# A layer-norm stage moved ahead of its gather, the last node stage split around the last edge stage, and two ReLU halves given to ScalarE

## The chip, the cores and the metric

One core of one Trainium2 chip. The metric is the device time of one execution in microseconds (us).

## The reference, cut to what matters

100,000 nodes and 25,000 edges with 64 features go through four graph layers; each layer gathers rows by `src`, sums messages by `dst` (sorted), and ends in a residual and a layer norm. All arithmetic is in float32.

```python
def gcn_conv(x, W, b, src, dst, n):            # layer 0, twice with a relu between
    h = x @ W
    loop = jnp.arange(n, dtype=src.dtype)
    s = jnp.concatenate([src, loop])
    d = jnp.concatenate([dst, loop])
    deg = jax.ops.segment_sum(jnp.ones_like(d, dtype=h.dtype), d, num_segments=n)
    dinv = jnp.where(deg > 0, jax.lax.rsqrt(deg), 0.0)
    norm = dinv[s] * dinv[d]
    msg = h[s] * norm[:, None]
    out = jax.ops.segment_sum(msg, d, num_segments=n)
    return out + b
...
x = _layernorm(x + _L0_gnn_ref(x, edge_index, L0_gnn_W1, ...), axis=-1)
x = _layernorm(x + _L1_gnn_ref(x, edge_attr_64, src, dst, ...), axis=-1)   # gated messages, batch norm
x = _layernorm(x + _L2_gnn_ref(x, edge_index, L2_gnn_W, ...), axis=-1)     # sum, linear, batch norm, relu
x = _layernorm(x + _L3_gnn_ref(x, edge_index, edge_weight1, ...), axis=-1) # weighted, two rounds, sigmoid
```

## The kernel before

The work runs in stages, one after the other: edge stages over 25 blocks of 1,000 edges (the names e0 to e8, d1, and h0, h1, hd) and node stages over 100 chunks of 1,000 nodes (node0, node1, node2). A value is a tile of 128 partitions by 500 columns, two halves of 500 nodes or edges with 64 features each; four slots of buffers and of PSUM banks are in flight. GpSimd gathers rows for edges by 200 indirect transfers of 125 rows a pass: two passes of the input (xs, xd), then five passes (ov0 to ov4), each of which starts when the edge stage ahead of it (e0, e1, e3, e5, e7) has stored its table. The stage order is e0, node0, e1, d1, e2, e3, e4, node1, e5, h0, h1, hd, e6, e6s, e7, node2, e8; while ov0 is gathered node0 runs, under ov1 d1, under ov2 e4 and node1, under ov3 h0 to e6, and under ov4 node2. At the end node2 writes all node rows of the output, and GpSimd then overwrites the rows of destination nodes with the rows that e8 left, by 200 indirect transfers straight from the row buffer on the chip. In the second source stage (e1) and the destination chain (d1) the first product has two halves in two banks; ScalarE rectifies one and VectorE the other.

Of the kernel before, what the change touches and what calls it, by code (L numbers as in the profile page):

```python
# [7 lines left out]
I32 = mybir.dt.int32  # L8
# [6 lines left out]
TILE = 125  # L15
# [4 lines left out]
NODE2_EARLY = 32  # L20
# [4 lines left out]
EPS = 1e-5  # L25

# [146 lines left out]
def gnn(nc, xt, x, src_in, dstp, ea_in, ea_tiles, ew, w1, w2, w2t, b1, b2, wf, bf, g1, be1, g2, be2,  # L173
# [19 lines left out]
    EA_S = dram("ea_sorted", EDGES + 2, D)  # L193
    EA_T = dram("ea_tiles", BLOCKS, ROWP, 512)

    ctx = ExitStack()
    with ctx:
# [45 lines left out]
        def buffers(names, rows=()):  # L243
# [8 lines left out]
            for k, entry in enumerate(names):  # L252
                for name in entry.split():
# [8 lines left out]
        carry = sb("carry", [128, 1])  # L262
        row_var = sb("row_var", [TILE, 4, TILES])
# [29 lines left out]
        P_node0 = Phase(sems, NODE_CHUNKS, {"hid": 1, "relu0": 1, "relu1": 1, **LN}, {"ld": 1, "st": 1})  # L293
        P_e1 = Phase(sems, BLOCKS, {"tr": 1, "vec": 3, "hid": 1, "relu0": 1, "relu1": 1, "g": 1, "msg": 1, "scan": 4,
                                    "row": 1, "evrow": 1}, {"ld": 2, "lf": 2, "st": 3})
        P_d1 = Phase(sems, BLOCKS, {"tr": 1, "evd": 1, "vec": 3, "hid": 1, "relu0": 1, "relu1": 1, "g": 1, "sum": 4, **LN},
                     {"ld": 2, "lf": 3, "st": 2})
# [8 lines left out]
        P_h0 = Phase(sems, BLOCKS, {"hid": 1, "relu0": 1, "relu1": 1, **LN}, {"ld": 1, "st": 1})  # L306
# [8 lines left out]
        P_node2 = Phase(sems, NODE_CHUNKS, NODE2, {"ld": 1, "st": 2})  # L315
        P_e8 = Phase(sems, BLOCKS, {"tr": 1, "vec": 3, "g": 1, "msg": 1, "scan": 4, "sum": 2, "sig": 1, "add": 1,
                                    **LN, "row": 1, "evrow": 1}, {"ld": 2, "lf": 3, "lx": 1})
# [13 lines left out]
        s_tiles = sem("s_tiles")  # L331
        s_same, s_flags = sem("s_same"), sem("s_flags")
# [29 lines left out]
        for P in (P_node0, P_h0, P_e4, P_node1, P_e6, P_e6s, P_node2, P_join):  # L362
            P.B = nodes
# [14 lines left out]
        def _(sp):  # L378
# [92 lines left out]
            def run_groups(P, load, store):  # L471
# [111 lines left out]
            def load(i, u):  # L583
                n = P_e1.at(i, u)
                P_e1.free(sp, "tr", i, u)
                gathered(sp, "ov0", i, u)
                yield rows(0, u), OV[0][n, :, :]
                P_e1.free(sp, "hid", i, u)
                yield P_e1.B["in0"][:, u, :], XS[n, :, :]
# [17 lines left out]
            def load(i, u):  # L607
                n = P_d1.at(i, u)
                P_d1.free(sp, "tr", i, u)
                gathered(sp, "xd", i, u)  # L610
                yield rows(0, u), XDR[n, :, :]
                P_d1.free(sp, "vec", i, u)
                yield P_d1.B["in0"][:, u, :], SUM0[n, :, :]

            def late(i, u):
                n = P_d1.at(i, u)
                P_d1.free(sp, "sum", i, u)
                yield P_d1.B["in1"][:, u, :], SUM1[n, :, :]
                yield from factors(P_d1, "d", u, n)

            def store(i, u):
                n = P_d1.at(i, u)
                P_d1.wait(sp, "evd", n)
                yield XD[n, :, :], P_d1.B["o1"][:, u, :]
# [97 lines left out]
            def load(i, u):  # L722
                P_h0.free(sp, "y", i, u)
                yield P_h0.B["in0"][:, u, :], XD[P_h0.at(i, u), :, :]

            def store(i, u):
                P_h0.wait(sp, "out", P_h0.at(i, u))
                yield X1H[P_h0.at(i, u), :, :], P_h0.B["o0"][:, u, :]
            run_groups(P_h0, load, store)
            P_h0.all_done(sp)  # L730

            def load(i, u):
# [62 lines left out]
            def load(i, u):  # L795
                P_node2.free(sp, "vec", i, u)
                yield P_node2.B["in0"][:, u, :], X2[P_node2.at(i, u), :, :]

            def store(i, u):
                P_node2.wait(sp, "evrow", P_node2.at(i, u))  # L800
                chunk = out.rearrange("(k p t) f -> k p (t f)", p=TILE, t=TILES)[P_node2.at(i, u), :, :]
                yield chunk[0:112, :], flat(u)[0:112, :]
                yield chunk[112:TILE, :], flat(u)[112:TILE, :]
            run_groups(P_node2, load, store)
            P_node2.all_done(sp)
# [15 lines left out]
            def last(i, u):  # L821
                P_e8.free(sp, "add", i, u)
                yield P_e8.B["in1"][:, u, :], X3D[P_e8.at(i, u), :, :]

            run(P_e8, (("ld", load), ("lf", late), ("lx", last)), lambda i, u: ())
# [6 lines left out]
        def _(po):  # L832
# [124 lines left out]
            P_node2.all_done(po)  # L957
            base = copies[0]

            def body(i, us):  # L960
                for u in us:
                    n = 4 * i + u

                    scattered(po, i, u)
                    po.tensor_copy(gidx[:, u, :], idx_last[:, bass.ds(n * TILES, TILES)]).then_inc(s_gcopy, 1)
                    sems.wait(po, s_gcopy, base + n + 1)
                    P_e8.wait(po, "evrow", n)
                    for t in range(TILES):
                        po.indirect_dma_start(  # L969
                            out, bass.IndirectOffsetOnAxis(ap=gidx[:, u, t:t + 1], axis=0),  # L970
                            rows_out[0:TILE, u, t, :], None, bounds_check=NODES - 1, oob_is_err=False)\
                          .then_inc(s_final[u], 16)
            in_groups(po, FOURS, body)
# [12 lines left out]
        def _(pe):  # L986
# [46 lines left out]
            one(bank[2][0:1, 0:NAT], nat[:, 8, 249:250], ident[0:NAT, 0:NAT])  # L1033
            one(bank[3][0:1, 0:NAT], nat[:, 9, 249:250], ident[0:NAT, 0:NAT]).then_inc(s_pe_small, 1)
# [73 lines left out]
            def tr(i, u):  # L1108
                P_e1.landed(pe, "ld", i, u)
# [19 lines left out]
            def tr(i, u):  # L1129
                P_d1.landed(pe, "ld", i, u)  # L1130
                P_d1.free(pe, "rstd", i, u)
                to_features(at_bank(P_d1, u, 0), rows_in[0][:, u]).then_inc(P_d1.s("tr"), 1)
# [18 lines left out]
            in_turn(pe, P_d1, [(0, tr), (1, hid), (3, var), (2, y), (1, g)])  # L1151
# [85 lines left out]
            node0(P_h0)  # L1237
# [48 lines left out]
            in_turn(pe, P_e7, [(0, hid), (2, h), (2, rows)])  # L1286
# [33 lines left out]
            node2(P_node2)  # L1320
# [21 lines left out]
            in_turn(pe, P_e8, [(3, var), (1, g), (2, y), (0, tr), (3, rows)])  # L1342
# [3 lines left out]
        def _(ac):  # L1346
# [112 lines left out]
            in_turn(ac, P_d1, [(0, ev), (1, relu), (3, root), (2, sq)])  # L1459
# [109 lines left out]
            node0(P_h0)  # L1569
# [50 lines left out]
            in_turn(ac, P_e7, [(0, ev), (2, evrow)])  # L1620
# [32 lines left out]
            node2(P_node2)  # L1653
# [21 lines left out]
        def _(dv):  # L1675
# [101 lines left out]
            dv.wait_ge(s_pe_small, 1)  # L1777
            step(v.tensor_copy(tiny[:, 0, :], bank[2][0:1, 0:NAT]))
# [20 lines left out]
            assert steps[0] == SETUP_ROWS  # L1799
            dv.wait_ge(s_iota, 2)  # L1800
# [170 lines left out]

            def source(i, u):
# [21 lines left out]
            in_turn(dv, P_e1, [(2, sums), (1, relu), (0, source)])  # L1994
# [3 lines left out]
            def sums(i, u):  # L1998
# [4 lines left out]
                P_d1.wait(dv, "evd", n)  # L2003
# [3 lines left out]

            def relu(i, u):
# [17 lines left out]
            in_turn(dv, P_d1, [(2, layer), (0, sums), (1, relu), (3, last)])  # L2026
# [190 lines left out]
            node0(P_h0)  # L2217
# [79 lines left out]
            in_turn(dv, P_e7, [(2, times), (1, sums)])  # L2297
# [35 lines left out]
            node2(P_node2)  # L2333
# [21 lines left out]
            def add(i, u):  # L2355
# [75 lines left out]
```

## Time and profile before

| what | value |
|---|---|
| median of 3 runs | 4086.62 us (4083.67 to 4091.36) |
| the profiled execution | 4089.82 us, span 4088.2 us |
| busy PE / DVE / ACT / POOL | 2780.5 / 2447.3 / 2110.6 / 2270.4 us |
| share of the chain that ended last | PE 36%, issue 18%, DVE 16%, POOL 15%, ACT 9%, DMA 4% |
| mean DMA rate | 161 GB/s |

PE is TensorE, DVE VectorE, ACT ScalarE, POOL GpSimd. No engine is busy all through: the stages have different limits, so a change is read from the windows of the stages that it touches. PEclk is the granted clock of TensorE as a share of full speed.

### The profile page before, as it was taken

The page shows a single profiled execution, that of the slowest core. Times are in us where ns is not written, and L with a number is a line of the kernel's source. Part 1 is how long each engine was busy: PE and PEld are TensorE (multiplying, and loading weights), DVE is VectorE, ACT ScalarE, POOL GpSimd, SP SyncE. Part 2 cuts the span into 40 slices and gives each one's busy share as a digit, 9 for nine tenths or more (in the row PEclk, how much of TensorE's full clock was granted, in tenths as well). Part 3 has the DMA queues.
Part 4 walks back from the last instruction along what each step waited for, and adds up shares of the span by engine and source line. Part 5 has one row for each costly group of instructions (what it writes and reads, how often), then busy time and mean ns, then how long its engine had stood idle before and what let it go on. Part 6 is the DMA issues. An engine that isn't in the chain of part 4 may idle for free.

```text
span 4088.2 us, 48752 instructions
## 1 busy us (share of the span) xinstructions
PE 2780.5 (68%) x7590; PEld 1189.7 (29%) x7590; DVE 2447.3 (60%) x4063; ACT 2110.6 (52%) x3413; POOL 2270.4 (56%) x1885
## 2 busy tenths in 40 slices
PE   2963999943476992157887687656655999994541
PEld 1433222221122441112333322223222545552220
DVE  3976333364477887864556953543576777776750
ACT  0222656610133448687887655445422888884541
POOL 6777777788588840087830048760001888303777
PEclk9975999965588995578998788878876999997765
DMA  5358555463577984365554743375664344328740
GB/s 135 95 141 281 161 163 162 140 180 115 174 219 217 296 262 145 137 179 153 176 165 153 233 154 108 88 237 167 192 204 155 101 124 122 105 91 206 188 106 18
DMA packets 413306, 659.42 MB, mean 161 GB/s; under 512 B 110601, under 2 KB 335610, under 8 KB 413088
## 3 DMA queue, kind: packets, MB, share of 16 engines
q1 hardware_dynamic: 323760, 584.90, 46.6%
q0 software_dynamic: 89456, 73.61, 8.1%
q14 instruction: 70, 0.57, 0.0%
q8 instruction: 20, 0.33, 0.0%
HBM read 397.95 MB, written 290.42 MB: 168 GB/s over the span
## 4 chain that ended last, share of the span: by engine, by line
PE 36%; issue 18%; DVE 16%; POOL 15%; ACT 9%; DMA 4%; SPq 1%; DVEq 1%; POOLq 1%; ACTq 0%
PE banks L1010 27%; POOL gat L902 10%; DVE bufs L1946 5%; ACT bufs L1358 4%; DVE bufs L1951 4%; POOL out L969 3%; PE banks L1006 3%; PE banks L1023 3%; PE banks L1060 3%; ACT bufs L1360 2%; DVE bufs L1860 1%; ACT bufs L1536 1%; DVE bufs L2181 1%; DVE carry L1948 1%; DMA ov<-gat 1%
## 5 line engine op out<-in xcount | busy, mean ns | idle before, releaser
L902 POOL DMA_INDIRECT gat<-tab,gidx x1000 | 1332.6, 1333 | 350.2 <-issue 306.8
L1010 PE MATMUL banks<-bufs,mats 128*128 128x500 f32 (+1 forms) x1850 | 857.4, 689 | 214.0 <-DVE bufs L2289 95.3
L1951 DVE TENSOR_TENSOR bufs<-bufs 128x500 f32<-128x500 f32 x825 | 557.1, 679 | 275.5 <-DMA bufs<-rows 132.0
L1010 PE MATMUL banks<-bufs,C 128*128 128x500 f32 x800 | 455.5, 697 | 236.6 <-DVE bufs L1951 140.3
L902 POOL DMA_INDIRECT gat<-in_x,gidx x400 | 522.2, 1305 | 140.6 <-issue 128.8
L893 POOL COPY gidx<-src_info 125x16 int32 (+2 forms) x65 | 18.2, 279 | 983.2 <-DMA tab<-rows_out 979.1
L1010 PE MATMUL banks<-bufs,J 128*128 128x500 f32 x1050 | 533.3, 638 | 27.0 <-ACT bufs L1352 26.9
L1010 PEld LDWEIGHTS banks<-bufs,mats 128*128 128x128 f32 (+1 forms) x1850 | 279.6, 211 | 720.5 <-issue 232.2
L1358 ACT ACTIVATE bufs<-banks,cols 128x500 f32<-128x500 f32 x525 | 350.3, 667 | 194.8 <-PE banks L1010 194.6
L1860 DVE SCALAR_TENSOR_TENSOR bufs<-banks,cols,bufs 128x500 f32<-128x500 f32 x225 | 165.7, 736 | 407.7 <-ACT bufs L1360 407.0
L1000 PE MATMUL banks<-ident,bufs 128*125 128x128 f32 x600 | 163.8, 423 | 357.3 <-DVE carry L1948 198.7
L1946 DVE TENSOR_TENSOR_SCAN bufs<-same_in,carry,bufs 64x500 f32<-64x500 f32 (+1 forms) x300 | 376.6, 1255 | 32.8 <-DVE bufs L1860 5.0
L1360 ACT ACTIVATE bufs<-bufs 128x500 f32<-128x500 f32 x525 | 325.2, 619 | 16.7
L969 POOL DMA_INDIRECT out<-rows_out,gidx x200 | 253.5, 1267 | 120.1 <-issue 115.2
L1858 DVE TENSOR_TENSOR bufs<-banks,bufs 128x500 f32<-128x500 f32 x200 | 135.5, 677 | 302.2 <-ACT bufs L1360 302.2
L1010 PEld LDWEIGHTS banks<-bufs,C 128*128 128x128 f32 x800 | 165.4, 225 | 469.5 <-issue 178.9
L993 PE MATMUL banks<-ident,rows_in 125*128 125x125 f32 x800 | 147.0, 322 | 213.8 <-DMA bufs<-xs 130.6
L1010 PEld LDWEIGHTS banks<-bufs,J 128*128 128x128 f32 x1050 | 199.8, 202 | 287.7 <-issue 239.8
L1352 ACT ACTIVATE bufs<-banks,cols 128x500 f32<-128x500 f32 x225 | 151.4, 676 | 245.0 <-PE banks L1023 172.4
L1000 PEld LDWEIGHTS banks<-ident,bufs 128*125 128x125 f32 x600 | 136.0, 303 | 454.5 <-DVE carry L1948 169.3
L1375 ACT ACTIVATE rows_out<-banks 125x512 f32<-125x512 f32 x150 | 88.9, 593 | 338.6 <-PE banks L1000 221.1
L1023 PE MATMUL banks<-bufs,mats 128*64 128x500 f32 x700 | 203.6, 661 | 63.7 <-DVE bufs L1865 63.7
(222 smaller groups left out, 3676.1 us busy)
## 6 DMA issues: line engine op xcount, KB each, us to landing
x<-bufs SPq DMA_DIRECT2D x200, 250.0 KB
bufs<-x SPq DMA_DIRECT2D x200, 250.0 KB
tab<-rows_out SPq DMA_DIRECT2D x125, 256.0 KB
rows_in<-ov SPq DMA_DIRECT2D x125, 256.0 KB
ov<-gat POOLq DMA_DIRECT2D x60, 512.0 KB, 4.0
bufs<-rows SPq DMA_DIRECT2D x200, 125.0 KB, 4.3
bufs<-in_xt SPq DMA_DIRECT2D x100, 250.0 KB
out<-rows_out SPq DMA_DIRECT2D x100, 224.0 KB
```

The costliest lines, as they stand in the source:

```text
L902: po.indirect_dma_start(dst[0:TILE, u, at, :], None, source, bass.IndirectOffsetOnAxis(ap=gidx[:, u, t:t + 1], axis=0), bounds_check=bound ...
L969: po.indirect_dma_start(out, bass.IndirectOffsetOnAxis(ap=gidx[:, u, t:t + 1], axis=0), rows_out[0:TILE, u, t, :], None, bounds_check=NODE ...
L993: last = nc.tensor.transpose(dst[:, TILE * j:TILE * j + TILE], rows[:, 128 * j:128 * j + 128], ident[0:TILE, 0:TILE])
L1000: last = nc.tensor.transpose(dst[0:TILE, 128 * j:128 * j + 128], value[:, TILE * j:TILE * j + TILE], ident[:, :])
L1010: return mm(dst, w, v, start=True, stop=True)
L1023: last = mm(at_bank(P, u, k)[rows, :], M[name][:, rows], P.B[buf][:, u, :], start=not more, stop=True)
L1352: act(P.B[buf][:, u, :], at_bank(P, u, k), ACT.Square, bias=bias).then_inc(P.s(sq), 1)
L1358: act(P.B[buf][:, u, :], at_bank(P, u, k), ACT.Ln, bias=K["eps"]).then_inc(P.s(lnv), 1)
L1360: act(P.B[buf][:, u, :], P.B[buf][:, u, :], ACT.Exp, scale=-0.5).then_inc(P.s(name), 1)
L1860: ins = v.scalar_tensor_tensor(out=P.B[out][:, u, :], in0=at_bank(P, u, ky), scalar=bias, in1=P.B[rs][:, u, :], op0=ALU.add, op1=ALU.mult)
L1946: part(2 * h + 1, v.tensor_tensor_scan(out=out[lo, u, :], data0=flags(0, n, lo), data1=msg[lo, u, :], initial=carry[lo, 0:1], op0=ALU.mult ...
L1951: return v.tensor_tensor(out, a, b, op)
```

## The change

Stage h0 moves from behind e5 to behind node0. It now turns the gathered rows itself (transposes on TensorE, evacuation on ScalarE), stores them as XD, and stores its own result; d1, which did the turning before, loads XD instead. In e1 and d1 ScalarE rectifies both halves. The last node stage is split: its first 64 chunks, then e8, then the other 36. e8 stores its finished rows to a table in HBM; GpSimd brings them back block by block and scatters a block once as many groups of four node chunks are stored as a small table, worked out at the start from the last destination of each block, says. In e8 the addition of the residual becomes a second TensorE product in place of a VectorE addition. The turns of the engines in e7 and e8 are reordered.

```diff
+        P_h0 = Phase(sems, BLOCKS, {"tr": 1, "evd": 1, "hid": 1, "relu0": 1, "relu1": 1, **LN}, {"ld": 1, "st": 2})
         P_e1 = Phase(sems, BLOCKS, {"tr": 1, "vec": 3, "hid": 1, "relu0": 1, "relu1": 1, "g": 1, "msg": 1, "scan": 4,
                                     "row": 1, "evrow": 1}, {"ld": 2, "lf": 2, "st": 3})
-        P_d1 = Phase(sems, BLOCKS, {"tr": 1, "evd": 1, "vec": 3, "hid": 1, "relu0": 1, "relu1": 1, "g": 1, "sum": 4, **LN},
-                     {"ld": 2, "lf": 3, "st": 2})
+        P_d1 = Phase(sems, BLOCKS, {"vec": 3, "hid": 1, "relu0": 1, "relu1": 1, "g": 1, "sum": 4, **LN},
+                     {"ld": 1, "lf": 4, "st": 1})
         P_e2 = Phase(sems, BLOCKS, {"tr": 1, "turn": 1, "evs": 1, "vec": 3, **LN, "mask": 1, "scan": 4, "t": 1, "evf": 1, "evc": 1,
                                     "bnf": 1, "bnc": 1}, {"ld": 4, "lf": 3, "st": 3})
...
-        P_e8 = Phase(sems, BLOCKS, {"tr": 1, "vec": 3, "g": 1, "msg": 1, "scan": 4, "sum": 2, "sig": 1, "add": 1,
-                                    **LN, "row": 1, "evrow": 1}, {"ld": 2, "lf": 3, "lx": 1})
+        P_node2a = Phase(sems, NODE2_FIRST, NODE2, {"ld": 1, "st": 2})
+        P_e8 = Phase(sems, BLOCKS, {"tr": 1, "vec": 3, "g": 1, "msg": 1, "scan": 4, "sum": 2, "sig": 1,
+                                    **LN, "row": 1, "evrow": 1}, {"ld": 2, "lf": 3, "lx": 1, "st": 1})
+        P_node2b = Phase(sems, NODE_CHUNKS - NODE2_FIRST, NODE2, {"ld": 1, "st": 2})
...
             def load(i, u):
+                P_h0.free(sp, "tr", i, u)
+                gathered(sp, "xd", i, u)
+                yield rows(0, u), XDR[P_h0.at(i, u), :, :]
+
+            def store(i, u):
+                n = P_h0.at(i, u)
+                P_h0.wait(sp, "evd", n)
+                yield XD[n, :, :], P_h0.B["in0"][:, u, :]
+                P_h0.wait(sp, "out", n)
+                yield X1H[n, :, :], P_h0.B["o0"][:, u, :]
+            run(P_h0, (("ld", load),), store)
+            P_h0.all_done(sp)
...
                 n = P_d1.at(i, u)
-                P_d1.free(sp, "tr", i, u)
-                gathered(sp, "xd", i, u)
-                yield rows(0, u), XDR[n, :, :]
                 P_d1.free(sp, "vec", i, u)
                 yield P_d1.B["in0"][:, u, :], SUM0[n, :, :]
 
             def late(i, u):
                 n = P_d1.at(i, u)
                 P_d1.free(sp, "sum", i, u)
+                yield P_d1.B["o1"][:, u, :], XD[n, :, :]
                 yield P_d1.B["in1"][:, u, :], SUM1[n, :, :]
                 yield from factors(P_d1, "d", u, n)
 
             def store(i, u):
                 n = P_d1.at(i, u)
-                P_d1.wait(sp, "evd", n)
-                yield XD[n, :, :], P_d1.B["o1"][:, u, :]
                 P_d1.wait(sp, "out", n)
                 yield X1D[n, :, :], P_d1.B["o0"][:, u, :]
...
@@ -720,16 +744,6 @@
             P_e5.all_done(sp)
 
             def load(i, u):
-                P_h0.free(sp, "y", i, u)
-                yield P_h0.B["in0"][:, u, :], XD[P_h0.at(i, u), :, :]
-
-            def store(i, u):
-                P_h0.wait(sp, "out", P_h0.at(i, u))
-                yield X1H[P_h0.at(i, u), :, :], P_h0.B["o0"][:, u, :]
-            run_groups(P_h0, load, store)
-            P_h0.all_done(sp)
-
-            def load(i, u):
                 P_h1.free(sp, "mask", i, u)
                 yield P_h1.B["in0"][:, u, :], X1H[P_h1.at(i, u), :, :]
             run_groups(P_h1, load, lambda i, u: ())
...
@@ -792,17 +806,28 @@
             run(P_e7, (("ld", load), ("lf", late)), store)
...
-                yield chunk[0:112, :], flat(u)[0:112, :]
-                yield chunk[112:TILE, :], flat(u)[112:TILE, :]
-            run_groups(P_node2, load, store)
-            P_node2.all_done(sp)
+            def last_nodes(P, first):
+
+                def load(i, u):
+                    P.free(sp, "vec", i, u)
+                    yield P.B["in0"][:, u, :], X2[P.at(i, u) + first, :, :]
+
+                def store(i, u):
+                    P.wait(sp, "evrow", P.at(i, u))
+                    chunk = out.rearrange("(k p t) f -> k p (t f)", p=TILE, t=TILES)[P.at(i, u) + first, :, :]
+                    yield chunk[0:112, :], flat(u)[0:112, :]
+                    yield chunk[112:TILE, :], flat(u)[112:TILE, :]
+
+                def done(i):
+
+                    for u in range(4):
+                        P.stored(sp, "st", i, u)
+                    sp.sem_inc(s_nodes_out, 1)
+
+                run_groups(P, load, store, done)
+                P.all_done(sp)
+
+            last_nodes(P_node2a, 0)
 
...
+            def store(i, u):
+                n = P_e8.at(i, u)
+                P_e8.wait(sp, "evrow", n)
+                yield OUT_E[n, :, :], flat(u)
+
+            run(P_e8, (("ld", load), ("lf", late), ("lx", last)), store)
+            P_e8.all_done(sp)
+
+            last_nodes(P_node2b, NODE2_FIRST)
...
@@ -954,23 +987,32 @@
                             TAB[t], D, TABLE_ROWS - 1, OV[t], back)
                 all_stored(f"ov{t}")
 
...
-                            rows_out[0:TILE, u, t, :], None, bounds_check=NODES - 1, oob_is_err=False)\
-                          .then_inc(s_final[u], 16)
-            in_groups(po, FOURS, body)
+            po.wait_ge(s_need, 3)
+
+            def fetch_rows(k):
+
+                i, u = divmod(k, 4)
+                scattered(po, i, u)
+                P_e8.landed(po, "st", i, u)
+                po.dma_start(gat[:, u, :, :].rearrange("p t f -> p (t f)"), OUT_E[k, :, :]).then_inc(s_rows_back[u], 16)
+                po.tensor_copy(gidx[:, u, :], idx_last[:, k * TILES:(k + 1) * TILES]).then_inc(s_gcopy, 1)
+
+            for k in (0, 1):
+                fetch_rows(k)
+            for k in range(BLOCKS):
+                if k + 2 < BLOCKS:
+                    fetch_rows(k + 2)
+                i, u = divmod(k, 4)
+                po.wait_ge(s_rows_back[u], 16 * (i + 1))
+                po.wait_ge(s_gcopy, base + k + 1)
+                groups = po.value_load(needed[0:1, 4 * k + 3:4 * k + 4], min_val=1, max_val=NODE_CHUNKS // 4)
+                sems.wait(po, s_nodes_out, groups)
+                for t in range(TILES):
+                    po.indirect_dma_start(
+                        out, bass.IndirectOffsetOnAxis(ap=gidx[:, u, t:t + 1], axis=0),
+                        gat[0:TILE, u, t, :], None, bounds_check=NODES - 1, oob_is_err=False)\
+                      .then_inc(s_final[u], 16)
 
 
...
@@ -1106,6 +1149,27 @@
             node0(P_node0)
 
             def tr(i, u):
+                P_h0.landed(pe, "ld", i, u)
+                P_h0.free(pe, "out", i, u)
+                to_features(at_bank(P_h0, u, 0), rows_in[0][:, u]).then_inc(P_h0.s("tr"), 1)
+
+            def hid(i, u):
+                P_h0.wait(pe, "evd", P_h0.at(i, u))
+                hidden(P_h0, u, "in0").then_inc(P_h0.s("hid"), 1)
+
+            def y(i, u):
+                P_h0.wait(pe, "relu0", P_h0.at(i, u))
+                P_h0.wait(pe, "relu1", P_h0.at(i, u))
+                mm(at_bank(P_h0, u, 0), C[:, :], P_h0.B["in0"][:, u, :], start=True, stop=False)
+                back(P_h0, u, 0, "w2ca", "w2cb", "a", "b", more=True).then_inc(P_h0.s("y"), 1)
+
+            def var(i, u):
+                variance(P_h0, i, u, 1)
+
+            in_turn(pe, P_h0, [(2, y), (3, var), (1, hid), (0, tr)])
+            P_h0.all_done(pe)
+
+            def tr(i, u):
                 P_e1.landed(pe, "ld", i, u)
                 P_e1.free(pe, "msg", i, u)
                 to_features(at_bank(P_e1, u, 0), rows_in[0][:, u]).then_inc(P_e1.s("tr"), 1)
...
                 variance(P_d1, i, u, 0)
 
-            in_turn(pe, P_d1, [(0, tr), (1, hid), (3, var), (2, y), (1, g)])
...
+            in_turn(pe, P_e7, [(2, h), (3, rows), (0, hid)])
             P_e7.all_done(pe)
 
...
             def y(i, u):
-                P_e8.wait(pe, "add", P_e8.at(i, u))
-                one(at_bank(P_e8, u, 1), C[:, :], P_e8.B["c"][:, u, :]).then_inc(P_e8.s("y"), 1)
+                P_e8.landed(pe, "lx", i, u)
+                P_e8.wait(pe, "sig", P_e8.at(i, u))
+                acc(at_bank(P_e8, u, 1), (C[:, :], P_e8.B["in1"][:, u, :]), (C[:, :], P_e8.B["c"][:, u, :])).then_inc(P_e8.s("y"), 1)
 
             def var(i, u):
...
+            node2(P_node2b)
 
 
...
@@ -1429,26 +1491,44 @@
 
             node0(P_node0)
 
+            def ev(i, u):
+                P_h0.stored(ac, "st", i, u)
+                P_h0.free(ac, "y", i, u)
+                P_h0.wait(ac, "tr", P_h0.at(i, u))
+                act(P_h0.B["in0"][:, u, :], at_bank(P_h0, u, 0), ACT.Copy).then_inc(P_h0.s("evd"), 1)
+
+            def relu(i, u):
+                P_h0.free(ac, "y", i, u)
+                P_h0.wait(ac, "hid", P_h0.at(i, u))
+                act(P_h0.B["a"][:, u, :], at_bank(P_h0, u, 0), ACT.Relu, bias=K["b1"]).then_inc(P_h0.s("relu0"), 1)
+
+            def sq(i, u):
+                square(P_h0, i, u, 0, K["cb2"])
+
+            def root(i, u):
+                rstd(P_h0, i, u, 1)
+
+            in_turn(ac, P_h0, [(2, sq), (3, root), (1, relu), (0, ev)])
...
                 P_e1.free(ac, "g", i, u)
                 P_e1.wait(ac, "hid", P_e1.at(i, u))
                 act(P_e1.B["c"][:, u, :], at_bank(P_e1, u, 0), ACT.Relu, bias=K["b1"]).then_inc(P_e1.s("relu0"), 1)
+                act(P_e1.B["d"][:, u, :], at_bank(P_e1, u, 1), ACT.Relu, bias=K["b1"]).then_inc(P_e1.s("relu1"), 1)
 
             def evrow(i, u):
...
-
-            def ev(i, u):
-                P_d1.stored(ac, "st", i, u)
-                P_d1.wait(ac, "tr", P_d1.at(i, u))
-                act(P_d1.B["o1"][:, u, :], at_bank(P_d1, u, 0), ACT.Copy).then_inc(P_d1.s("evd"), 1)
 
...
                 act(P_d1.B["c"][:, u, :], at_bank(P_d1, u, 0), ACT.Relu, bias=K["b1"]).then_inc(P_d1.s("relu0"), 1)
+                P_d1.free(ac, "out", i, u)
+                act(P_d1.B["d"][:, u, :], at_bank(P_d1, u, 1), ACT.Relu, bias=K["b1"]).then_inc(P_d1.s("relu1"), 1)
 
             def sq(i, u):
                 square(P_d1, i, u, 1, K["cb2"])
...
@@ -1664,11 +1743,11 @@
                 rstd(P_e8, i, u, 0, "b")
 
             def evrow(i, u):
-
-                scattered(ac, i, u)
-                rows_evac(P_e8, i, u, 1, stored=False)
-
-            in_turn(ac, P_e8, [(3, root), (2, sq), (1, sig), (3, evrow)])
+                rows_evac(P_e8, i, u, 1)
+
+            in_turn(ac, P_e8, [(3, root), (2, sq), (4, evrow), (1, sig)])
+            P_e8.all_done(ac)
+            node2(P_node2b)
...
             assert steps[0] == SETUP_ROWS
+            dv.wait_ge(s_need, 1)
+            v.tensor_scalar(needed[:, :], needed[:, :], 12, None, ALU.logical_shift_right).then_inc(s_need, 1)
+            dv.wait_ge(s_need, 2)
+            v.tensor_scalar(needed[:, :], needed[:, :], 2, NODE_CHUNKS // 4, ALU.add, ALU.min).then_inc(s_need, 1)
             dv.wait_ge(s_iota, 2)
             ends = [0]
...
@@ -1969,6 +2053,17 @@
 
             node0(P_node0)
 
+            def relu(i, u):
+                P_h0.free(dv, "y", i, u)
+                P_h0.wait(dv, "hid", P_h0.at(i, u))
+                relu_hidden(P_h0, i, u, 1, "b")
+
+            def last(i, u):
+                normed(P_h0, i, u, 0, K["cb2"])
+
+            in_turn(dv, P_h0, [(1, relu), (3, last)])
+            P_h0.all_done(dv)
+
             def source(i, u):
                 n = P_e1.at(i, u)
                 P_e1.landed(dv, "ld", i, u)
...
-                P_e1.free(dv, "g", i, u)
-                P_e1.wait(dv, "hid", P_e1.at(i, u))
-                relu_hidden(P_e1, i, u, 1, "d")
-
             def sums(i, u):
                 n = P_e1.at(i, u)
                 P_e1.stored(dv, "st", i, u)
@@ -1991,7 +2081,7 @@
                 own(P_e1, "msg", n, tt(P_e1.B["o1"][:, u, :], at_bank(P_e1, u, 0), P_e1.B["sdinv"][:, u, :], ALU.mult))
                 scan(P_e1, n, u, P_e1.B["e"], P_e1.B["o1"])
 
-            in_turn(dv, P_e1, [(2, sums), (1, relu), (0, source)])
...
                 tt(P_d1.B["f"][:, u, :], P_d1.B["f"][:, u, :], P_d1.B["dinv"][:, u, :], ALU.mult).then_inc(P_d1.s("vec"), 1)
-
-            def relu(i, u):
-                P_d1.free(dv, "out", i, u)
-                P_d1.wait(dv, "hid", P_d1.at(i, u))
-                relu_hidden(P_d1, i, u, 1, "d")
 
             def layer(i, u):
                 n = P_d1.at(i, u)
@@ -2023,7 +2107,7 @@
             def last(i, u):
                 normed(P_d1, i, u, 1, K["cb2"], rs="d")
 
-            in_turn(dv, P_d1, [(2, layer), (0, sums), (1, relu), (3, last)])
+            in_turn(dv, P_d1, [(2, layer), (0, sums), (3, last)])
...
-
             def last(i, u):
                 P_e8.free(dv, "row", i, u)
                 normed(P_e8, i, u, 1, None, stored=False, rs="b")
 
-            in_turn(dv, P_e8, [(2, add), (1, sums), (3, last), (0, source)])
+            in_turn(dv, P_e8, [(3, last), (1, sums), (0, source)])
+            P_e8.all_done(dv)
+            node2(P_node2b)
```

## Rows read from the trace of the kernel before

**Rows 1.** Windows: start:end, length; busy PE, PEld, DVE, ACT, POOL; PEclk, DMA, GB/s

```profile
811.00:1115.00 304.00, 132.21 (x408) 54.34 (x406) 156.20 (x229) 36.59 (x59) 215.99 (x179) 0.62 0.50 153
1115.00:1318.00 203.00, 134.79 (x400) 44.49 (x400) 150.82 (x226) 76.03 (x126) 162.60 (x130) 0.87 0.76 214
...
2390.00:2507.00 117.00, 103.30 (x300) 30.39 (x300) 34.98 (x50) 62.54 (x100) 92.41 (x80) 0.92 0.45 128
...
3153.00:3703.00 550.00, 529.44 (x1800) 269.76 (x1800) 391.89 (x601) 458.55 (x850) 292.86 (x240) 0.99 0.37 108
3703.00:3800.00 97.00, 45.88 (x112) 22.41 (x112) 70.30 (x105) 44.05 (x54) 44.67 (x37) 0.71 0.99 238
```

**Rows 2.** The chain that ended last, in order of time: start, length, what

```profile
1077.51 3.25 DMA ov<-gat
```

**Rows 3.** The costliest groups: gathers, and the last scatter

```profile
L902 POOL DMA_INDIRECT gat<-tab,gidx x1000 | 1332.6, 1333 | 350.2 <-issue 306.8
...
L969 POOL DMA_INDIRECT out<-rows_out,gidx x200 | 253.5, 1267 | 120.1 <-issue 115.2
```

More of the change, by code:

```diff
@@ L19 @@
 BLOCKS = EDGES // PACK
-NODE2_EARLY = 32
 CHUNK_BUFFERS = 11
@@ L25 @@
 EPS = 1e-5
+NODE2_FIRST = 64
 class Sems:
@@ L193, in gnn @@
     EA_S = dram("ea_sorted", EDGES + 2, D)
+    OUT_E = dram("out_edges", BLOCKS, ROWP, 512)
     EA_T = dram("ea_tiles", BLOCKS, ROWP, 512)
@@ L262, in gnn @@
         carry = sb("carry", [128, 1])
+        needed = sb("needed", [1, NAT], I32)
         row_var = sb("row_var", [TILE, 4, TILES])
@@ L305, in gnn @@
                                     "evrow": 1}, {"ld": 2, "lf": 1, "st": 3})
-        P_h0 = Phase(sems, BLOCKS, {"hid": 1, "relu0": 1, "relu1": 1, **LN}, {"ld": 1, "st": 1})
         P_h1 = Phase(sems, BLOCKS, {"vec": 1, "act": 2, **LN, "h": 1, "mask": 1, "bnf": 1}, {"ld": 1})
@@ L314, in gnn @@
                                     "out": 1, "row": 1, "evrow": 1}, {"ld": 2, "lf": 2, "st": 3})
-        P_node2 = Phase(sems, NODE_CHUNKS, NODE2, {"ld": 1, "st": 2})
-        P_e8 = Phase(sems, BLOCKS, {"tr": 1, "vec": 3, "g": 1, "msg": 1, "scan": 4, "sum": 2, "sig": 1, "add": 1,
-                                    **LN, "row": 1, "evrow": 1}, {"ld": 2, "lf": 3, "lx": 1})
+        P_node2a = Phase(sems, NODE2_FIRST, NODE2, {"ld": 1, "st": 2})
+        P_e8 = Phase(sems, BLOCKS, {"tr": 1, "vec": 3, "g": 1, "msg": 1, "scan": 4, "sum": 2, "sig": 1,
+                                    **LN, "row": 1, "evrow": 1}, {"ld": 2, "lf": 3, "lx": 1, "st": 1})
+        P_node2b = Phase(sems, NODE_CHUNKS - NODE2_FIRST, NODE2, {"ld": 1, "st": 2})
         s_w, s_nat, s_srcf, s_rows = sem("s_w"), sem("s_nat"), sem("s_srcf"), sem("s_rows")
@@ L331, in gnn @@
         s_tiles = sem("s_tiles")
+        s_need, s_nodes_out = sem("s_need"), sem("s_nodes_out")
+        s_rows_back = [sem(f"s_rows_back{u}") for u in range(4)]
         s_same, s_flags = sem("s_same"), sem("s_flags")
@@ L361, in gnn @@
         nodes = buffers(("in0", "in1", "a", "b", "c", "d", "e", "g", "h", "o0", "o1"))
-        for P in (P_node0, P_h0, P_e4, P_node1, P_e6, P_e6s, P_node2, P_join):
+        for P in (P_node0, P_h0, P_e4, P_node1, P_e6, P_e6s, P_node2a, P_node2b, P_join):
             P.B = nodes
@@ L469, in _, with run_groups @@
                              .to_broadcast([64, BLOCKS, COLS + 1])).then_inc(s_flags, 16)
-            def run_groups(P, load, store):
+            def run_groups(P, load, store, done=None):
                 last = P.in_slot(0)
@@ L494, in run_groups @@
                     stores(i, slots(0))
+                    if done:
+                        done(i)
                 loads(last - 1, slots(last - 1))
                 stores(last - 2, slots(0))
+                if done:
+                    done(last - 2)
                 stores(last - 1, slots(last - 1))
+                if done:
+                    done(last - 1)
+                    done(last)
             def run(P, loads, store):
@@ L793, in _, with load @@
             P_e7.all_done(sp)
[L795 to L801, printed above, removed]
-                yield chunk[0:112, :], flat(u)[0:112, :]
-                yield chunk[112:TILE, :], flat(u)[112:TILE, :]
-            run_groups(P_node2, load, store)
-            P_node2.all_done(sp)
+            def last_nodes(P, first):
+                def load(i, u):
+                    P.free(sp, "vec", i, u)
[12 more added lines that the diff above has]
+            last_nodes(P_node2a, 0)
             def load(i, u):
@@ L821, in last @@
             def last(i, u):
-                P_e8.free(sp, "add", i, u)
+                P_e8.free(sp, "y", i, u)
                 yield P_e8.B["in1"][:, u, :], X3D[P_e8.at(i, u), :, :]
-            run(P_e8, (("ld", load), ("lf", late), ("lx", last)), lambda i, u: ())
+            def store(i, u):
[5 more added lines that the diff above has]
+            last_nodes(P_node2b, NODE2_FIRST)
             for u in range(4):
@@ L955, in _ @@
                 all_stored(f"ov{t}")
-            P_node2.all_done(po)
             base = copies[0]
[L960 to L970, printed above, removed]
-                            rows_out[0:TILE, u, t, :], None, bounds_check=NODES - 1, oob_is_err=False)\
-                          .then_inc(s_final[u], 16)
-            in_groups(po, FOURS, body)
+            po.wait_ge(s_need, 3)
[20 more added lines that the diff above has]
+                      .then_inc(s_final[u], 16)
         def by_tile(rows):
@@ L1033, in _ @@
             one(bank[2][0:1, 0:NAT], nat[:, 8, 249:250], ident[0:NAT, 0:NAT])
+            one(bank[6][0:1, 0:NAT], nat[:, 1, 249:250], ident[0:NAT, 0:NAT])
             one(bank[3][0:1, 0:NAT], nat[:, 9, 249:250], ident[0:NAT, 0:NAT]).then_inc(s_pe_small, 1)
@@ L1127, in _ @@
             P_e1.all_done(pe)
[L1129 to L1132, printed above, removed]
             def hid(i, u):
                 P_d1.wait(pe, "vec", P_d1.at(i, u))
+                P_d1.free(pe, "rstd", i, u)
                 P_d1.free(pe, "out", i, u)
@@ L1149, in var @@
                 variance(P_d1, i, u, 0)
-            in_turn(pe, P_d1, [(0, tr), (1, hid), (3, var), (2, y), (1, g)])
+            in_turn(pe, P_d1, [(1, hid), (3, var), (2, y), (1, g)])
             P_d1.all_done(pe)
@@ L1235, in _ @@
             P_e5.all_done(pe)
-            node0(P_h0)
             plain_ln(P_h1, "h")
@@ L1284, in rows @@
                 rows_of(P_e7, i, u, 1, "e", "scan")
-            in_turn(pe, P_e7, [(0, hid), (2, h), (2, rows)])
+            in_turn(pe, P_e7, [(2, h), (3, rows), (0, hid)])
             P_e7.all_done(pe)
@@ L1319, in node2 @@
                 P.all_done(pe)
-            node2(P_node2)
+            node2(P_node2a)
             def tr(i, u):
@@ L1340, in rows @@
                 rows_of(P_e8, i, u, 1)
-            in_turn(pe, P_e8, [(3, var), (1, g), (2, y), (0, tr), (3, rows)])
+            in_turn(pe, P_e8, [(1, g), (3, var), (4, rows), (2, y), (0, tr)])
+            P_e8.all_done(pe)
+            node2(P_node2b)
         @block.scalar
@@ L1430, in _ @@
             node0(P_node0)
+            def ev(i, u):
[12 more added lines that the diff above has]
+            in_turn(ac, P_h0, [(2, sq), (3, root), (1, relu), (0, ev)])
+            P_h0.all_done(ac)
             def relu(i, u):
@@ L1457, in root @@
                 rstd(P_d1, i, u, 0, "d")
-            in_turn(ac, P_d1, [(0, ev), (1, relu), (3, root), (2, sq)])
+            in_turn(ac, P_d1, [(1, relu), (3, root), (2, sq)])
             P_d1.all_done(ac)
@@ L1567, in _ @@
             P_e5.all_done(ac)
-            node0(P_h0)
             soft(P_h1)
@@ L1618, in evrow @@
                 rows_evac(P_e7, i, u, 1)
-            in_turn(ac, P_e7, [(0, ev), (2, evrow)])
+            in_turn(ac, P_e7, [(3, evrow), (0, ev)])
             P_e7.all_done(ac)
@@ L1652, in node2 @@
                 P.all_done(ac)
-            node2(P_node2)
+            node2(P_node2a)
             def sig(i, u):
@@ L1777, in _ @@
             dv.wait_ge(s_pe_small, 1)
+            v.tensor_copy(needed[:, :], bank[6][0:1, 0:NAT]).then_inc(s_need, 1)
             step(v.tensor_copy(tiny[:, 0, :], bank[2][0:1, 0:NAT]))
@@ L1992, in sums @@
                 scan(P_e1, n, u, P_e1.B["e"], P_e1.B["o1"])
-            in_turn(dv, P_e1, [(2, sums), (1, relu), (0, source)])
+            in_turn(dv, P_e1, [(2, sums), (0, source)])
             P_e1.all_done(dv)
@@ L2002, in sums @@
                 P_d1.free(dv, "hid", i, u)
-                P_d1.wait(dv, "evd", n)
                 own(P_d1, "vec", n, tt(P_d1.B["f"][:, u, :], P_d1.B["o1"][:, u, :], P_d1.B["dinv"][:, u, :], ALU.mult), 1)
@@ L2006, in sums @@
                 tt(P_d1.B["f"][:, u, :], P_d1.B["f"][:, u, :], P_d1.B["dinv"][:, u, :], ALU.mult).then_inc(P_d1.s("vec"), 1)
-            def relu(i, u):
-                P_d1.free(dv, "out", i, u)
-                P_d1.wait(dv, "hid", P_d1.at(i, u))
-                relu_hidden(P_d1, i, u, 1, "d")
             def layer(i, u):
@@ L2215, in _ @@
             P_e5.all_done(dv)
-            node0(P_h0)
             soft(P_h1)
@@ L2295, in times @@
                                        op0=ALU.add, op1=ALU.mult).then_inc(P_e7.s("out"), 1)
-            in_turn(dv, P_e7, [(2, times), (1, sums)])
+            in_turn(dv, P_e7, [(3, times), (1, sums)])
             P_e7.all_done(dv)
@@ L2332, in node2 @@
                 P.all_done(dv)
-            node2(P_node2)
+            node2(P_node2a)
             def source(i, u):
@@ L2353, in sums @@
                 tt(x2, x2, P_e8.B["dinv"][:, u, :], ALU.mult).then_inc(P_e8.s("sum"), 1)
-            def add(i, u):
-                P_e8.landed(dv, "lx", i, u)
-                P_e8.wait(dv, "sig", P_e8.at(i, u))
-                c = P_e8.B["c"][:, u, :]
-                tt(c, c, P_e8.B["in1"][:, u, :], ALU.add).then_inc(P_e8.s("add"), 1)
             def last(i, u):
```

## The prediction

> Three places are touched, each with its own limit. Between node0's end and d1's start lie 304 us [rows 1] in which e1 needs its gather: the last ov0 store lands near 1081 us [rows 2], while VectorE has 156 us of work. So e1 is paced by GpSimd, and the 117 us of h0 [rows 1] fit in front of it. With its transposes h0 should take about 140 us there; e1 then starts near 950 us and needs some 160 us, one ReLU less, so its end stays within 10 us (+10). Behind e5 h0's 117 us go: a gather pass takes about 337 us [rows 3], but h1 to e6s still outlast it (-117).
>
> d1 is 203 us with VectorE busy 151 [rows 1]. It loses a VectorE ReLU per block (0.67 us each, 17 us), the transposes and a load; e2 behind it can only follow its own gather, so I count -25. The turns of e7: -10.
>
> The end: after node2 385 us remain to 4088, of which the scatter takes 374 [rows 3]. Now 64 chunks take 352 us (550 x 0.64), just about one gather pass, then e8 runs freely. It kept DMA 99% busy at about 10 us a block [rows 1], and its rows now go to HBM and back, so I count 285 us; 36 chunks take 198, and about 35 us for the last two blocks' scatter. That is 870 instead of 935 us (-65).
>
> Sum: 4087 + 10 - 117 - 25 - 10 - 65 = 3880 us.
>
> The strongest way to slower: h0 and the gather slow each other, so that e1 ends 120 us later, and e8 with its added traffic takes 100 us more than counted: about 4100 us.
>
> I predict 3880 us, 3820 to 3945; faster 0.94, same 0.02, slower 0.04.

## The result and the profile after

The kernel after takes 3955.53 us (median, 3950.12 to 3956.98), the kernel before 4088.64 us beside it: a ratio of 0.9673, with an interval from 0.9657 to 0.969. So 133 us are saved, where 207 were forecast, and the time lies above the range. The profiled execution has a span of 3953.7 us.

Where the time went is read by the starts of stages in the two chains of waits:

| start of | before | after | difference so far | step |
|---|---|---|---|---|
| h0, which before stood behind e5 (after: h1) | 2390.56 | 2405.12 | +14.6 | +14.6 |
| e7 | 2923.27 | 2821.62 | -101.7 | -116.2 |
| last node stage | 3153.57 | 3008.12 | -145.5 | -43.8 |
| end of the span | 4088.2 | 3953.7 | -134.5 | +11.0 |

The windows of the kernel after that answer to [rows 1] (same columns): h0, e1, d1, the first 64 chunks of node2, e8, the other 36 chunks, and the rest, in which only the last rows are scattered.

```profile
821.00:967.00 146.00, 121.00 (x400) 38.66 (x400) 34.79 (x50) 75.78 (x125) 116.45 (x101) 0.94 0.54 160
967.00:1129.00 162.00, 106.69 (x400) 46.77 (x400) 136.05 (x200) 43.53 (x75) 89.02 (x73) 0.78 0.83 257
1129.00:1290.00 161.00, 111.42 (x300) 28.92 (x300) 131.65 (x201) 78.58 (x126) 130.56 (x100) 0.90 0.78 217
...
3008.00:3370.00 362.00, 340.01 (x1154) 173.32 (x1155) 250.63 (x385) 293.41 (x544) 291.44 (x238) 0.98 0.40 114
3370.00:3706.00 336.00, 172.14 (x400) 86.38 (x398) 186.09 (x275) 138.96 (x175) 165.91 (x157) 0.74 0.68 177
3706.00:3914.00 208.00, 193.33 (x648) 98.13 (x648) 140.80 (x216) 165.23 (x307) 76.68 (x70) 0.97 0.37 105
3914.00:3953.00 39.00, 0.00 (x0) 0.00 (x0) 0.00 (x0) 0.00 (x0) 28.56 (x24) 0.50 0.14 27
```

d1 fell from 203 to 161 us, as its lighter work promised. e8 is the surprise: 336 us, with no engine busy for more than 56% of it. The gather groups and the scatter on the page of the kernel after answer to [rows 3]:

```profile
L935 POOL DMA_INDIRECT gat<-tab,gidx x1000 | 1337.7, 1338 | 350.2 <-issue 306.3
...
L1012 POOL DMA_INDIRECT out<-gat,gidx x200 | 247.3, 1237 | 236.2 <-issue 221.2
```

The gathers cost what they did. To follow [rows 2], GpSimd's instructions in order of time (start, us, what), first of the kernel before, around the start and the end of the pass ov1:

```profile
1116.16 0.19 POOL L893 COPY gidx<-src_info 125x16 int32<-125x16 int32 x1 [36.37 <-DMA tab<-rows_out]
...
1491.03 0.59 POOL L916 DMA_DIRECT2D ov<-gat  x1 [1.86 <-DMA gat<-tab,gidx]
```

and of the kernel after, from the end of the pass ov0 on:

```profile
1078.63 0.59 POOL L949 DMA_DIRECT2D ov<-gat  x1 [2.41 <-DMA gat<-tab,gidx]
1129.28 0.19 POOL L926 COPY gidx<-src_info 125x16 int32<-125x16 int32 x1 [50.06 <-DMA tab<-rows_out]
...
1511.36 0.59 POOL L949 DMA_DIRECT2D ov<-gat  x1 [0.96 <-DMA gat<-tab,gidx]
```

ov0 ends where it did, near 1079 us. e1 ends 13 us later (1129 in place of 1116), the pass ov1 starts with it and ends 20 us later, and e2, whose statistics start at 1549.15 us before and at 1564.79 us after, follows. What set the end of e2 is another thing in the two kernels. Before, the chain of waits enters e2 with the last store of d1's result (x1d) and then runs through e2's own blocks, 8.4 us each, with no wait for a gathered row:

```profile
1311.55 2.17 DMA x1d<-bufs
1318.17 4.37 DMA bufs<-rows
1335.22 5.30 PE banks L1006 x12
1343.63 5.30 PE banks L1006 x12
```

After, it runs through the gather pass, up to its last rows, and through no more than the last blocks of e2:

```profile
1509.62 3.25 DMA ov<-gat
1514.84 3.99 DMA bufs<-xs
1520.99 5.84 PE banks L1048 x12
```

### The profile page after: what moved, and what is told of

Same layout as the page of the kernel before. It is cut to its first block, busy times and chain, and to the rows that moved or that the text cites. A ratio compares the mean times of both kernels' runs of the same rounds, so it can differ in the third digit from the quotient of the medians.

```text
span 3953.7 us, 48671 instructions
## 1 busy us (share of the span) xinstructions
PE 2772.6 (70%) x7642; PEld 1187.0 (30%) x7642; DVE 2392.5 (61%) x3991; ACT 2139.0 (54%) x3463; POOL 2284.1 (58%) x1910
## 4 chain that ended last, share of the span: by engine, by line
PE 36%; DVE 20%; issue 15%; ACT 11%; POOL 10%; DMA 4%; SPq 1%; DVEq 1%; POOLq 0%; ACTq 0%
PE banks L1052 28%; POOL gat L935 9%; DVE bufs L2030 7%; DVE bufs L2035 6%; ACT bufs L1420 4%; PE banks L1065 3%; PE banks L1103 3%; ACT bufs L1422 2%; DVE carry L2032 1%; DVE bufs L1944 1%; ACT bufs L1616 1%; PE banks L1048 1%; PE banks L1163 1%; SPq L520 1%; DVE bufs L2265 1%
## 5 line engine op out<-in xcount | busy, mean ns | idle before, releaser
L1052 PE MATMUL banks<-bufs,mats 128*128 128x500 f32 (+1 forms) x1850 | 843.1, 671 | 356.4 <-DVE bufs L2426 149.6
L2035 DVE TENSOR_TENSOR bufs<-bufs 128x500 f32<-128x500 f32 x800 | 537.0, 679 | 176.1 <-ACT bufs L1706 51.0
L1052 PE MATMUL banks<-bufs,C 128*128 128x500 f32 x750 | 426.2, 699 | 259.6 <-DVE bufs L2035 164.6
L1012 POOL DMA_INDIRECT out<-gat,gidx x200 | 247.3, 1237 | 236.2 <-issue 221.2
L1942 DVE TENSOR_TENSOR bufs<-banks,bufs 128x500 f32<-128x500 f32 x200 | 135.6, 678 | 378.0 <-ACT bufs L1422 378.0
L1052 PEld LDWEIGHTS banks<-bufs,C 128*128 128x128 f32 x750 | 152.2, 223 | 469.4 <-DVE bufs L2035 175.7
L1042 PE MATMUL banks<-ident,bufs 128*125 128x128 f32 x600 | 150.9, 398 | 198.1 <-DVE carry L2032 196.2
L1414 ACT ACTIVATE bufs<-banks 128x500 f32<-128x500 f32 x300 | 167.9, 586 | 105.0 <-PE banks L1052 66.1
L1052 PE MATMUL banks<-last_rows,bufs 100*125 100x501 f32 x400 | 172.9, 595 | 44.0 <-DVE bufs L1968 44.0
```

The source lines that it names most:

```text
L1012: po.indirect_dma_start(out, bass.IndirectOffsetOnAxis(ap=gidx[:, u, t:t + 1], axis=0), gat[0:TILE, u, t, :], None, bounds_check=NODES - 1 ...
L1042: last = nc.tensor.transpose(dst[0:TILE, 128 * j:128 * j + 128], value[:, TILE * j:TILE * j + TILE], ident[:, :])
L1052: return mm(dst, w, v, start=True, stop=True)
L1414: act(P.B[buf][:, u, :], at_bank(P, u, k), ACT.Square, bias=bias).then_inc(P.s(sq), 1)
L1942: ins = v.tensor_tensor(P.B[out][:, u, :], at_bank(P, u, ky), P.B[rs][:, u, :], ALU.mult)
L2035: return v.tensor_tensor(out, a, b, op)
```

## Experiments

Each run has a ratio to the kernel before, taken beside it: 4095.52 us there (4092.26 us beside the run with the end as before) against 4088.64 us above. So a difference of a few us between two runs says little, and where it matters the ratios are compared.

### The sums first in e8's turn

```diff
-            in_turn(dv, P_e8, [(3, last), (1, sums), (0, source)])
+            in_turn(dv, P_e8, [(1, sums), (3, last), (0, source)])
```

> The kernel after, with one line changed: in the last edge stage (e8) VectorE's turn takes the sums of the block before ahead of the final product of the block three back, instead of behind it. Theory 1 (the order of the turn): in the kernel after, VectorE stands still 5.3 us at the head of each turn for ScalarE's Exp, which itself waits for TensorE's two products, which wait for VectorE's last product of the turn before; this closed loop is the 13.2 us of a block. With the sums first the wait is covered: a block takes about 10 us, e8 about 260 us in place of 336, and the kernel about 3880 us (3865 to 3900). Theory 2 (the added trip of the rows through HBM, or GpSimd's fetch and scatter beside it, sets the block): 13 us a block stay, and the time is 3945 to 3965 us.

It took 3894.31 us (ratio 0.9503, 0.9486 to 0.9521). One turn of e8 in the kernel after, in order of time (start, us, engine, line and operation; in brackets the idle time before it and what ended it):

```profile
3592.07 2.03 PE L1052 MATMUL banks<-bufs,mats 128*128 128x500 f32 x2 [6.11 <-DVE bufs L2426]
3593.89 1.87 PE L1052 MATMUL banks<-bufs,J 128*128 128x500 f32 x2
3595.86 0.68 ACT L1420 ACTIVATE bufs<-banks,cols 128x500 f32<-128x500 f32 x1 [3.98 <-PE banks L1052]
3596.57 0.62 ACT L1422 ACTIVATE bufs<-bufs 128x500 f32<-128x500 f32 x1
3597.22 0.68 DVE L1942 TENSOR_TENSOR bufs<-banks,bufs 128x500 f32<-128x500 f32 x1 [5.29 <-ACT bufs L1422]
3597.82 0.73 DVE L2431 SCALAR_TENSOR_TENSOR bufs<-banks,cols,bufs 128x500 f32<-128x500 f32 x1
3598.68 1.25 DVE L2030 TENSOR_TENSOR_SCAN bufs<-same_in,carry,bufs 64x500 f32<-64x500 f32 x1
...
3601.71 1.98 DVE L2035 TENSOR_TENSOR bufs<-bufs 128x500 f32<-128x500 f32 x3
3604.44 0.68 DVE L2426 SCALAR_TENSOR_TENSOR bufs<-bufs 128x500 f32<-128x500 f32 x1
3605.25 2.03 PE L1052 MATMUL banks<-bufs,mats 128*128 128x500 f32 x2 [5.88 <-DVE bufs L2426]
```

Read as a loop: VectorE's last operation (L2426) lets TensorE make the product (mats) that the sums want and then the variance (J); ScalarE's Ln and Exp follow, then VectorE's final product (L1942), and only then the sums and the next L2426, 13.2 us after the one before. The product for the sums is made by 3594.1 us, but the sums wait behind L1942 until 3597.8. The change reordered TensorE's turn here too: it now makes the product for the sums ahead of the variance, where before the variance came first. The loop passes through both new orders; only VectorE's is put back here. The same with the sums first:

```profile
3581.70 1.81 PE L1052 MATMUL banks<-bufs,mats 128*128 128x500 f32 x2 [3.87 <-DVE bufs L2426]
3583.30 1.87 PE L1052 MATMUL banks<-bufs,J 128*128 128x500 f32 x2
3583.55 0.74 DVE L2431 SCALAR_TENSOR_TENSOR bufs<-banks,cols,bufs 128x500 f32<-128x500 f32 x1 [1.98 <-PE banks L1052]
...
3588.84 0.67 DVE L1942 TENSOR_TENSOR bufs<-banks,bufs 128x500 f32<-128x500 f32 x1
...
3591.69 1.56 PE L1052 MATMUL banks<-bufs,mats 128*128 128x500 f32 x2 [3.82 <-DVE bufs L2426]
```

A block takes 10.0 us here, and the wait at the head of the turn falls from 5.29 to 1.98 us. The windows of this run, e8 first:

```profile
3376.00:3651.00 275.00, 154.26 (x400) 76.74 (x400) 187.08 (x275) 138.95 (x175) 171.11 (x157) 0.80 0.87 218
3654.00:3858.00 204.00, 193.15 (x648) 98.04 (x648) 140.81 (x216) 165.22 (x306) 76.72 (x70) 0.98 0.37 106
```

275 us in place of 336, with the trip through HBM and GpSimd's work as they were: theory 2 falls. It is 15 us more than theory 1 counted. From the first L2426 to the last a block takes 10.3 us on average (12.7 us in the kernel after), and the start and the drain of the stage add 27 us. About every third block the chain of waits passes through a load of the rows of factors, 8.4 to 9.5 us from issue to landing, with DMA busy 87%; VectorE itself waited for these rows 10.8 us in all.

### The end as before

The whole last node stage, then e8, then the scatter from the row buffer, with all else as in the kernel after.

```diff
-            node2(P_node2a)
+            node2(P_node2)
...
-            in_turn(dv, P_e8, [(3, last), (1, sums), (0, source)])
-            P_e8.all_done(dv)
-            node2(P_node2b)
+            in_turn(dv, P_e8, [(2, add), (1, sums), (3, last), (0, source)])
```

> The kernel after with its end as before: the whole last node stage, then e8, then the scatter straight from the row buffer; the h0 move, the ReLU halves and the turns of e7 stay changed. Theory 1 (the split gives back in e8 all that the overlapped scatter saves: from the end of e7 to the end of the span the kernel after takes 946 us, the kernel before 935): about 3945 us (3930 to 3960), no slower than the kernel after. Theory 2 (the split is worth its counted 65 us, and the miss lies in another stage): about 4020 us.

It took 3941.61 us (0.9626, 0.9602 to 0.965). Its windows from the end of e7, which is at 3001.3 us here, node2 and then e8 with the scatter:

```profile
3001.00:3551.00 550.00, 530.03 (x1800) 269.89 (x1800) 391.74 (x601) 458.32 (x850) 291.70 (x239) 0.99 0.37 108
3551.00:3939.00 388.00, 145.15 (x350) 73.00 (x350) 202.24 (x300) 138.56 (x175) 264.27 (x225) 0.67 0.55 131
```

The stretches are close to those of the kernel before, 550 and 385 us [rows 1]. Without the split the kernel is a little faster (the interval lies below that of the kernel after, 0.9657 to 0.969): as it stands, the new end saves nothing. The split itself is not at fault. From the end of e7 to the end of the span this run takes 937 us, the kernel after 946 us, and the run with the sums first, which has the split, 884 us (3013.5 to 3897.2). So with e8's turn in the better order the new end is worth some 50 us, by the ratios as well (0.9503 against 0.9626).

### The ReLU halves back

```diff
-                act(P_e1.B["d"][:, u, :], at_bank(P_e1, u, 1), ACT.Relu, bias=K["b1"]).then_inc(P_e1.s("relu1"), 1)
...
+                relu_hidden(P_e1, i, u, 1, "d")
...
-            in_turn(dv, P_e1, [(2, sums), (0, source)])
+            in_turn(dv, P_e1, [(2, sums), (1, relu), (0, source)])
```

and the same in d1.

> The kernel after, with the second half of the first product in e1 and d1 rectified by VectorE again, as before. Theory 1 (e1, now starting behind h0, is paced by VectorE, and its end starts the gather pass ov1, which sets the end of e2; d1 lies in that pass's shadow): e1 grows by 25 x 0.73 = 18 us, e2 ends 18 us later, and the longer d1 is not seen: about 3973 us (3965 to 3985). Theory 2 (e1 is paced by the arrival of the gathered rows): no change, 3950 to 3960 us. If d1 counted too, some 35 us more: 3990 us.

It took 3974.77 us (0.9702, 0.9685 to 0.9719). Windows of this run, e1 and then d1:

```profile
967.00:1146.00 179.00, 119.55 (x400) 46.31 (x400) 152.92 (x225) 30.82 (x50) 90.21 (x74) 0.71 0.74 231
1146.00:1322.00 176.00, 112.30 (x288) 29.72 (x288) 142.57 (x217) 60.39 (x92) 142.43 (x112) 0.88 0.73 197
```

e1 grew by 17 us, as VectorE's busy time did (136 to 153), and e2's statistics started at 1581.23 us, 16.4 us later than in the kernel after. d1 grew too: 176 us after its start VectorE had done 217 of its 226 instructions there, where the kernel after had done all 201 in 161 us. When h1 starts, this run is 18.9 us behind the kernel after (2424.05 against 2405.12 us), so beyond the 17 us of e1 the longer d1 cost some 2 us at most.

### The turns of e7 back

```diff
-            in_turn(pe, P_e7, [(2, h), (3, rows), (0, hid)])
+            in_turn(pe, P_e7, [(0, hid), (2, h), (2, rows)])
...
-            in_turn(ac, P_e7, [(3, evrow), (0, ev)])
+            in_turn(ac, P_e7, [(0, ev), (2, evrow)])
...
-            in_turn(dv, P_e7, [(3, times), (1, sums)])
+            in_turn(dv, P_e7, [(2, times), (1, sums)])
```

> The kernel after, with the turns of TensorE, ScalarE and VectorE in e7 ordered as before. Theory 1 (the order alone took e7 from 233 to 188 us): e7 is back near 233 us and the kernel takes about 4000 us (3990 to 4010). Theory 2 (e7 is shorter because of what runs around it, its loads or the clock): 3950 to 3965 us.

It took 4006.06 us (0.9772, 0.9753 to 0.9792), and e7 took 233 us (2829.3 to 3062.6) in place of 187. Who waited for whom in e7 (total us, times, longest), in this run:

```profile
ACT rows_out L1437 <- PE banks L1042: 121.0, 23, 8.4
...
DVE bufs L2377 <- PE banks L1052: 49.2, 24, 3.7
```

and in the kernel after:

```profile
ACT rows_out L1437 <- PE banks L1042: 81.7, 25, 7.5
...
DVE bufs L2377 <- PE banks L1052: 1.5, 1, 1.5
```

L2377 is the last product of a block on VectorE. Taken three blocks back in place of two, it finds its input made; the 49 us that VectorE stood at the head of its turn are as many as e7 got shorter, while its own work stayed (165 us in this run, 163 in the kernel after). Theory 2 falls. The three lines went back together, so how much the orders of TensorE and ScalarE did is not shown.

### The h0 move alone

The kernel before, with only h0 moved and d1 loading what h0 stored:

```diff
+            run(P_h0, (("ld", load),), store)
+            P_h0.all_done(sp)
...
-                yield rows(0, u), XDR[n, :, :]
+                yield P_d1.B["o1"][:, u, :], XD[n, :, :]
```

> The kernel before with one part of the change alone: h0 behind node0, with d1 loading what h0 stored. The ReLU halves, the turns of e7, the whole last node stage and e8 are as before. Theory 1 (h0 falls off the path behind e5, 116 us, and fills the wait for ov0, but e1 then ends later, by the 13 us of the kernel after and the 18 us of a ReLU still on VectorE, and e2 with it): 4088 - 116 + 31 = about 4003 us (3990 to 4020). Theory 2 (h0 ahead of e1 gives back most of what it saves): 4050 us or more. If h0 were wholly hidden: 3972 us.

It took 4009.32 us (0.9788, 0.9769 to 0.9807), 86 us less than before beside it. GpSimd at the start and end of ov1:

```profile
1146.07 0.20 POOL L893 COPY gidx<-src_info 125x16 int32<-125x16 int32 x1 [66.95 <-DMA tab<-rows_out]
...
1523.41 0.60 POOL L916 DMA_DIRECT2D ov<-gat  x1 [1.04 <-DMA gat<-tab,gidx]
```

e1 ends 30 us later than before (1146 in place of 1116). By the starts of stages, this run is 28 us behind the kernel before when e5 has ended (h1 starts at 2418.30 us, h0 before at 2390.56), gains 110 us up to e7 (2840.80 against 2923.27), and ends 79 us ahead in the profiled executions (86 us by the medians). Theory 1 holds.

## Why the direction was right and the size too large

The forecast was 3880 us (3820 to 3945), the measured time 3955.53 us. The main cause of the gain is that the stage h0 left the path behind e5: the stretch from there to e7 shrank by 116.2 us, just the 117 us of h0, and the move alone, put into the kernel before, saved 86 us, since e1 then ended 30 us later. The new order of turns in e7 brought 44 us. The whole difference is +15 (up to the end of e5) - 116 - 44 + 11 (from e7's end on) = -134 us. The forecast had -15, -117, -10 and -65 for the same four. The main cause of the miss is the last of them, 76 us too good, and in it the order of VectorE's turn in e8; the first was 30 us too good. That the miss is no larger is luck: e7's turns brought 34 us more than was counted, and the forecast gave no reason for its 10.

**Moving h0: right.** It was forecast that h0 would take about 140 us in the wait for the gathered rows, and that the gather behind e5 would still end in time. h0 took 146 us there. The gather behind e5 took 355 us, not the 337 that were read from the sum of its transfers, but its last rows were sent at 2759 us, and the stages under it reach to 2822 us: nothing waited for it.

**e1's end within 10 us: nearly right.** e1 now starts behind h0, at 967 us, and is paced by VectorE, busy 136 of its 162 us; it ended 13 us later than before. With the second ReLU half back on VectorE in e1 and d1, e1 took 179 us and the kernel 3974.77 us: in e1 that part of the change is worth the 17 us that VectorE spends on it. (The forecast put one such ReLU at 0.67 us, 17 us in d1; in d1 of the kernel before it measures 0.73, 18 us.)

**25 us from d1: wrong.** The forecast saw that e2 can only follow its gather pass, and still counted a gain from d1. d1 did fall from 203 to 161 us, and next to nothing of it arrived. Before the change e2 did wait for d1's end and then ran at its own pace of 8.4 us a block. But the pass is started by the end of e1, not of d1, and already before the change e2 ended only 58 us after its last gathered row was sent (1491 to 1549 us); after it, when the chain of waits runs through the pass, 53 us (1511 to 1565). Some 5 us were to be had. Since e1 ended 13 us later and the pass took 382 us in place of 375, e2 ended 16 us later. The step that failed is that d1's end was taken as what e2 would go on waiting for, where the same sentence named the wait that took over.

**10 us from e7's turns: far too small.** They brought 44. The kernel after with the old turns took 4006.06 us. VectorE stood 49 us in e7 for a product of TensorE that had been asked for too late in the turn; with the new turns, which take it one block later, the wait is gone (1.5 us).

**65 us from the split end: wrong, and the largest miss.** From the end of e7 870 us were forecast in place of 935; it took 946. By parts: 362 us against 352 for the first 64 chunks, 336 against 285 for e8, 208 against 198 for the other 36 chunks, 39 against 35 for the last scatter. e8 is two thirds of it. It was said that e8 would run freely, at the 10 us a block of its start in the kernel before, with some more for the rows' way through HBM. This fits the kernel before: there VectorE took up the first 16 blocks 9.3 to 10.6 us apart, and the other nine 10.8 to 14.9 us apart, while ScalarE waited nine times, 74 us in all, for the scatter to let go of the row buffer. But the change also reorders e8's turn: VectorE begins with the final product of an older block, which waits for ScalarE's Exp, which waits for TensorE's variance, which waits in TensorE's queue behind a product that VectorE's last operation of the turn before releases. TensorE's own turn was reordered too: before, it made the variance first. So every turn holds the whole loop through three engines, 13.2 us a block, and VectorE idles 5.3 us at its head, the last 3 of them with the input of the next operation in its queue ready. With the sums put first again in VectorE's turn, that one line changed, a block took 10.0 us, e8 275 us and the kernel 3894.31 us. (Whether TensorE's order alone, put back, would break the loop as well was not tried.) With the old end put back whole, the kernel took 3941.61 us, so the split as built gained nothing; with the sums first the new end takes 884 us, some 50 us less than the old one, so most of the 65 us was there to be had. The step that failed is that e8 would run freely once the scatter let go of it. What was priced was DMA; what was not read was the order of the turns.

The Trainium skill, "TensorE: Matmul & The Clock Gate", section "Architectural detail: the array is 16× 32×32, not 1× 128×128", says that ScalarE and VectorE take their queues strictly in order. By that rule an operation whose input is ready can't pass one that waits; the trace agrees: in one turn of e8 the product that the sums want was made at 3594.1 us, and VectorE began the sums at 3597.8, behind the waiting final product.

The strongest way to slower, in which h0 and the gather would slow each other, did not come: the pass ov0 ended near 1079 us in both kernels. Its other half, an e8 slowed by its added traffic, names an e8 that did run 51 us over; but with the same traffic and only VectorE's order changed e8 took 275 us, less than was counted.

## What to carry to other kernels

Before a stage is priced by the busy times of its engines, write down each engine's order within a turn and look for a loop that passes through several engines: an operation at the head of a turn that needs the same turn's work of another engine can make the block as long as that whole loop. Two changes of the same kind did opposite things here: in e7 the head of VectorE's turn got a block more of slack (44 us gained), in e8 the work that had covered the wait was put behind it (61 us lost). And when a stage gets shorter, ask which event starts the transfer that the next stage waits for, and how little must change before that wait takes over: here e1's end started it, so 42 us off d1 were worth next to nothing and 17 us off e1 counted in full.

## What the runs showed of the hardware

The same gather pass is not the same length everywhere: ov0 ran from 722 to 1080 us in the kernel before, 357 us, while ov1, under d1 and e2, took 375 us there and 382 in the kernel after. DMA was busy 83% and 78% over those two stages, against 54% in node0 and 50% from node0's end to e1's, where ov0 lies. But of the two passes ov1 the longer had the less busy DMA; which part of the traffic slows a pass was not tried. And TensorE's granted clock followed VectorE's order: in e8 it was 0.74 of full speed on average with TensorE waiting about 6 us in each turn of 13.2, and 0.80 with the sums first, where it waits 3.9 us in 10.
